# Another order of ScalarE's and VectorE's work in the attention steps of a fused decoder layer

**Trace summary.** The page is one execution under the profiler, slowest core; times in us unless marked ns, Lnnn a source line. Parts: engine busy times, 40 slices in busy tenths (PEclk is TensorE's granted clock), DMA queues, the critical chain, the costliest instruction groups (busy, mean ns, idle before and its releaser), DMA issues. The chain is left out here.

```text
span 423.3 us, 16288 instructions
## 1 busy us (share of the span) xinstructions
PE 403.1 (95%) x5549; PEld 315.7 (75%) x5550; DVE 309.3 (73%) x847; ACT 295.4 (70%) x684; POOL 283.1 (67%) x476
## 2 busy tenths in 40 slices
PE   8989989999999999999999998969989999999997
PEld 5656656666666666666665676959979999999996
DVE  5859989999999999999998877714424434555444
ACT  7558989999999999999998594312213566666651
POOL 8647878888888888878888433665655363444442
PEclk9999999999999999999999999988998999999999
DMA  6154656666766776765444200021223354530001
GB/s 109 40 80 58 94 94 112 113 116 116 131 114 126 122 137 117 140 103 92 57 69 38 30 3 2 27 82 64 76 70 85 72 136 134 139 94 26 29 31 52
DMA packets 176325, 35.22 MB, mean 83 GB/s; under 512 B 145587, under 2 KB 174646, under 8 KB 176256
## 3 DMA queue, kind: packets, MB, share of 16 engines
q1 hardware_dynamic: 71296, 21.43, 23.1%
q10 hardware_dynamic: 102144, 6.81, 15.2%
q0 software_dynamic: 2816, 6.10, 4.1%
HBM read 20.86 MB, written 15.67 MB: 86 GB/s over the span
## 5 line engine op out<-in xcount | busy, mean ns | idle before, releaser
L1709 DVE TENSOR_TENSOR gT<-gT,psum 128x384 f32<-128x384 f32 x66 | 36.5, 553 | 76.7 <-PE psum L919 39.6
L1355 ACT ACTIVATE gT<-psum 128x384 f32<-128x384 f32 x70 | 33.8, 487 | 57.9 <-PE psum L919 26.6
L460 POOL TENSOR_TENSOR k_s<-pT,hmask_sb 128x1024 f32<-128x1024 f32 x32 | 60.9, 1904 | 18.0 <-issue 14.7
L633 POOL DMA_INDIRECT out<-yrow,token x38 | 37.0, 973 | 41.3 <-DVE yrow L1844 30.4
L1026 PE MATMUL psum<-wdn_sb,gT 128*128 (+1 forms) x420 | 60.4, 281 | 2.7 <-DVE rows_all L1723 1.1
L919 PE MATMUL psum<-fhT,wtile 128*128 128x128 f32 x456 | 57.2, 275 | 0.4 <-issue 0.4
L1026 PEld LDWEIGHTS psum<-wdn_sb,gT 128*128 128x128 f32 x420 | 53.7, 196 | 4.9 <-issue 3.3
L919 PE MATMUL psum<-hT_all,wup_sb 128*128 128x128 f32 x384 | 52.4, 285 | 5.1 <-issue 4.1
L919 PEld LDWEIGHTS psum<-fhT,wtile 128*128 128x128 f32 x456 | 53.9, 192 | 0.6 <-issue 0.6
L919 PEld LDWEIGHTS psum<-hT_all,wup_sb 128*128 128x128 f32 x384 | 48.5, 200 | 5.9 <-issue 4.7
L1453 DVE TENSOR_REDUCE mx_s<-psum 128x16 f32<-128x1024 f32 x33 | 40.4, 1224 | 10.9 <-PE psum L672 8.7
(11 more groups left out here) (193 smaller groups left out, 871.6 us busy)
## 6 DMA issues: line engine op xcount, KB each, us to landing
sorted_rows<-nowhere_row SPq DMA_DIRECT2D x38, 130.0 KB, 3.5
ring<-sorted_rows SPq DMA_DIRECT2D x30, 130.0 KB
wup_sb<-in_wup SPq DMA_DIRECT2D x14, 176.0 KB, 2.9
orow<-attention_out SPq DMA_DIRECT2D x31, 64.0 KB
ring<-in_ctxv ACTq DMA_DIRECT2D x60, 32.0 KB, 3.7
cross_keys<-in_ctxk ACTq DMA_DIRECT2D x14, 128.0 KB, 3.3
ring<-cross_keys SPq DMA_DIRECT2D x112, 16.0 KB
rows_all<-in_x ACTq DMA_DIRECT2D x10, 128.0 KB, 3.4
```

The costliest lines, as they stand in the source:

```text
L460: nc.gpsimd.tensor_tensor(k_s[:], pT[:].rearrange("p (b k) -> p b k", b=NB).unsqueeze(2).broadcast_to([P, NB, HG, S]), hmask_sb[:, 0:HG].u ...
L633: pool.indirect_dma_start(out=out, out_offset=bass.IndirectOffsetOnAxis(ap=token[p][:, 0:1], axis=0), in_=yrow[p][:, :], in_offset=None, b ...
L1355: nc.scalar.activation(gT[p][:].rearrange("p c q -> p (c q)"), ps_gate[p][:, 0:CH * P], ACT.Silu).then_inc(sem("f_act"), 1)
L1709: nc.vector.tensor_tensor(g, g, ps_up[k][:, 0:CH * P], ALU.mult).then_inc(sem("f_g"), 1)
```

**Starting point.**

| what | value |
|---|---|
| time, median of 3 | 422.1 us (421.72 to 422.92) |
| the profiled execution: its own time / its span | 425.59 us / 423.3 us |
| PE busy, of the span | 403.1 us (95%) |
| DVE busy | 309.3 us (73%) |
| ACT busy | 295.4 us (70%) |
| POOL busy | 283.1 us (67%) |
| 140 to 160 us: PE, DVE, ACT, POOL busy | 19.97, 19.43, 18.85, 17.23 us of 20 |
| mean granted TensorE clock | 0.987 |

**Task.**

```python
def self_attention(x, Wv, bv, Wo, bo):
    p = jnp.einsum('bsd,ed->bse', x, Wv) + bv
    p = p.reshape(b, s, 16, 8).transpose(0, 2, 1, 3)
    scores = jnp.einsum('bhqd,bhkd->bhqk', p, p) / math.sqrt(8)
    out = jnp.einsum('bhqk,bhkd->bhqd', softmax(scores), p)
    return jnp.einsum('bsd,ed->bse', out.reshape(b, s, 128), Wo) + bo
...
x = x + self_attention(layernorm(x), Wv, bv, Wo, bo)
x = x + cross_attention(layernorm(x), context, context)   # 16 heads, no projections
x = x + experts(layernorm(x))                             # best of 7, and a shared one
```

**Change tried.** In the pipelined steps ScalarE copies the cross output between the two self exponentials rather than behind both, and issues its half of the store of the self output behind the two copies of the self probabilities rather than behind the exponentials. VectorE inverts and normalises the self output between and around the two subtractions of the self scores. In the drain the self maxima, subtractions and exponentials of the last unit come earlier, and TensorE turns that unit ahead of a projection.

```diff
--- before.py
+++ after.py
@@ -937,10 +937,10 @@
             pe.wait_ge(sem("p_pT"), U)
             turn_rows(0)
             turn_back("x", U - 5)
+            turn("s", U - 1, 0)
+            turn("s", U - 1, 1)
             pe.wait_ge(sem("s_onT"), at(U - 3))
             project(U - 3)
-            turn("s", U - 1, 0)
-            turn("s", U - 1, 1)
             pe.wait_ge(sem("r_hTall"), 1)
             turn_rows(1)
             pe.wait_ge(sem("p_v"), U)
@@ -1248,16 +1248,17 @@
                     keys_out(u["proj"])
                 if live("soft_s"):
                     exp("s", u["soft_s"], 0)
-                    exp("s", u["soft_s"], 1)
-                if live("out"):
-                    second_store(u["out"])
                 if live("on_x"):
                     evicted("x", u["on_x"])
+                if live("soft_s"):
+                    exp("s", u["soft_s"], 1)
                 if live("q"):
                     output(u["q"])
                 if live("soft_s"):
                     turned("s", u["soft_s"], 0)
                     turned("s", u["soft_s"], 1)
+                if live("out"):
+                    second_store(u["out"])
                 if live("proj"):
                     values_out(u["proj"])
                 bulk_of_step(t)
@@ -1302,11 +1303,11 @@
                 nc.scalar.copy(lgT[k][0:rows, :], ps_lgT[0:rows, :]).then_inc(sem("r_lgT"), 1)
 
             evicted("x", U - 5)
-            output(U - 3)
             second_store(U - 2)
-            turned_rows(0)
             exp("s", U - 1, 0)
             exp("s", U - 1, 1)
+            output(U - 3)
+            turned_rows(0)
             turned("s", U - 1, 0)
             turned("s", U - 1, 1)
             exp("x", U - 4, 0)
@@ -1555,11 +1556,14 @@
                 mean_variance("s", u["pv_x"] + LAG["q"], u["pv_x"])
                 if live("soft_s"):
                     maxima("s", u["soft_s"])
-                    soften("s", u["soft_s"], 0)
-                    soften("s", u["soft_s"], 1)
                 if live("out"):
                     invert("s", u["out"])
+                if live("soft_s"):
+                    soften("s", u["soft_s"], 0)
+                if live("out"):
                     normalise("s", u["out"])
+                if live("soft_s"):
+                    soften("s", u["soft_s"], 1)
                 if live("st_x"):
                     dve.wait_ge(sem("x_x"), at(u["st_x"]))
                     moments("x", u["st_x"])
@@ -1640,13 +1644,13 @@
 
             mean_variance("s", U, U - 4)
             normalise("x", U - 6)
+            maxima("s", U - 1)
             invert("s", U - 2)
             normalise("s", U - 2)
-            maxima("s", U - 1)
+            soften("s", U - 1, 0)
+            soften("s", U - 1, 1)
             moments_x(U - 6)
             mean_variance("x", 33, U - 6)
-            soften("s", U - 1, 0)
-            soften("s", U - 1, 1)
             maxima("x", U - 4)
             soften_both("x", U - 4)
             residual(U - 3, ps_wo)
```

**After the run.** Slower: a run takes 3.6% more time than it did.

The changed kernel took 437.85 us (median of 10 runs, 435.25 to 440.77), the kernel before 422.51 us beside it (10 runs). The ratio is 1.0361, with a 95% interval of 1.0319 to 1.0403: slower, by about 15 us. The forecast was 448 us, between 434 and 461.

What follows compares the result with a forecast made beforehand. The prediction took the row's way through DRAM to bound the attention steps: a loop of 8.0 us, 1.0 us more than now, in about 27 steps adds 27 us, the rest small, giving 448 us, between 434 and 461.

Steps and rivals of the forecast that it cites:

- The late store closes a loop of one step: Attention stage: transpose, turns, copy's wait, store, read, next transpose follow in a ring, estimated at 8.0 us.
- It binds in about 27 steps: Attention stage: the ring of waits makes each of these steps 1.0 us longer than now, 27 us in all.
- its upper bound: Longest estimate of the ring in the attention stage: 1.35 + 3.6 + 3.6 = 8.5 us.
- The read can be quicker: Row's read from DRAM: issued at 52.38, needed about 0.2 us after 54.54, so 2.4 us or less if PE wasn't late.
- The lower bound of 7.3 us: Shortest estimate of the ring in the attention stage, with a read of 2.4 us or less.
- TensorE waits last for the row already before the change: Before the row's transpose at 153.07 us: PE idles 0.81 us for the row stored and read back through DRAM.
- ScalarE gains by the store's going: ScalarE's stream: its copy no longer stands behind a DMA issue, small, but PE will be waiting for the row anyway.
- The rest of the change is small: Cross output's copy and VectorE's reciprocal and normalisation move into gaps of tenths; the drain's swaps are worth under 1 us.

**Why the prediction was right in direction and range, and wrong in its way.**

The main cause of the measured outcome is the place of ScalarE's half of the store. With it alone put back the changed kernel took 421.08 us against 424.13 before (ratio 0.9926); with it alone moved in the kernel before, 439.89 us (1.0352), as much as the whole change (1.0361). The late store costs time in two ways. Its issue holds up ScalarE's bulk load and the first cross exponential behind it, about 9 us in all by the trace, and TensorE waits longer for the row that the store carries, 5.6 us.

- *The late store closes a loop of one step, transpose, turns, store, read, transpose, of about 8.0 us.* Right as a mechanism: in the changed kernel the chain of waits goes round it in the last steps, in 1.25 + 3.9 + 3.2 us, about 8.3 us.
- *It binds in about 27 steps and costs 1.0 us in each, 27 us.* This is the step that failed. It bound in six of the 29 steps, where TensorE waited 0.9 to 1.5 us for the row, 7.9 us in all; the kernel before had waited 2.3 us in three steps, so the loop added 5.6 us. In the other steps the store took 2.5 to 4.0 us until the read was issued, mostly about 3, and the row came in time within 7.3 us. The forecast took for its upper bound the 3.6 us of one step before, where both halves and two prefills went out at once, and set 8.0 us for every step.
- *The read can be quicker, 2.4 us or less, and the loop then 7.3 us.* Misread. The transpose that this read was for came at 55.62 us and not at about 54.8, and TensorE stood idle for it, in the kernel before:

```profile
55.62 0.33 PE L771 MATMUL psum<-id_sb,orow 128*128 128x128 f32 x1 [1.22 <-DMA orow<-attention_out]
```

So that read, issued at 52.38 us, took 3.2 us. With it the loop comes to 1.35 + 3.6 + 3.2 us, about 8.2 us. The lower bound of 7.3 us, and the middle of 8.0 us taken from it, rested on a misread line of the timeline.
- *TensorE waits last for the row already before the change, 0.81 us in the step looked at.* Misread. The 0.81 us stood at the weight load (PEld), not at the matmul. The cross scores were streaming meanwhile, in the kernel before:

```profile
152.06 1.09 PE L672 MATMUL psum<-ring,qT 64*64 64x512 f32 x8
153.07 0.33 PE L771 MATMUL psum<-id_sb,orow 128*128 128x128 f32 x1
```

They ran to 153.15, past the start of the transpose, so TensorE had no gap before this transpose, nor before most others: of the 29 that follow the first, it stood still before three. Steps with slack for the row don't pay for all of a delay; that is where the forecast of 27 us lost most of its size.
- *ScalarE gains by the store's going, since its copy no longer stands behind the issue; small, and hidden by TensorE's wait for the row.* The issue did go from ahead of the copy, but the forecast didn't ask what would stand behind the issue at its new place. There it delayed the bulk load, and with it the first cross exponential, from 2.45 to 2.77 us behind the transpose, and the steps without a wait for the row grew by as much, from 6.95 to 7.3 us. One more store of that shape at that place, with nothing waiting for its data, cost 2.1% (432.69 against 424.13 us). Of the 3.5% of the store moved alone, 1.4% or about 6 us are then left for the row's way, which agrees with the 5.6 us of idle time in the changed kernel's trace.
- *The rest of the change is small.* Its size was small, but not nothing: 0.7% faster with the store at its old place, and nothing to be seen with the store late.

So the time fell into the range by two terms where one was forecast: the row's loop, which had been put at 27 us and added 5.6 us, and the issue in ScalarE's stream, which had been left out and cost about 9.0 us by the same trace. That the range held was luck: with the row's term alone, at its measured size, the kernel would have taken about 428 us, an estimate from 422.5 + 5.6 us, and lain below it.

The Trainium skill, in "DMA: Bandwidth & Descriptors", section "Issuing engines are not separate DMA queues", says that spreading issues over engines saves only the sequencer's time, "which is usually small relative to the DMA itself". That fits the sizes here (0.61 us to issue, 2.5 us or more to land). But the runs show that this small part cost 2.1% of the kernel where a critical exponential stood behind it.

The Trainium skill, in "DMA: Bandwidth & Descriptors", section "Anatomy of one DMA — SWDGE (gpsimd) path", says that a wait for a semaphore happens on the issuing sequencer before the DMA is dispatched. The trace agrees for SyncE's read in the changed kernel: it was issued at 208.13 us, 0.01 us behind the landing of the later half of the store (203.81 + 4.31). ScalarE's store is late for another reason, its place in the stream: it stands behind the two copies, which wait for TensorE's turns, and went out 1.3 us behind the transpose, though its data were ready at 156.77 us, 2.4 us earlier.

**What to carry to other kernels.**

A DMA issue in a compute engine's stream has two prices, and both belong to its place: what the transfer's reader then waits for, and what stands behind the issue in the stream, above all another issue followed by critical work. When a transfer is moved behind a wait, ask whether its reader stands ahead of that wait in the next step; if so, a loop has been closed, and it costs only what it exceeds the present step by, so measure the slack first. Idle time at a weight load need not be idle time of TensorE, as the 0.81 us here were not: look at the end of the matmul before it.

**What the hardware showed beyond expectation.**

- ScalarE's late store took until the read's issue 2.5 to 4.0 us in the ordinary steps and 3.9 to 4.3 us in the last five, though the DMA engines were less busy there: in the profile's 40 slices their share falls from 5 and 6 tenths to between 3 and 5. It doesn't hang on the engine that issues it: in the kernel whose late half SyncE issued, the store took 3.7 to 4.2 us in the last four of these steps. Why it is slower there stays open, and with it why the loop bound just in these steps.
- The same half of the store, issued by SyncE behind TensorE's turns and behind its own prefills, made 22 of 29 steps 8.0 to 9.7 us long, 18 of them with TensorE waiting for the row, and the kernel 9.1% slower. It went out 1.2 to 3.6 us behind the transpose where ScalarE's went out 1.2 to 1.4 us behind it, and in the step looked at took 4.5 us until the read. How much of the loss is the later issue, how much SyncE's queue and how much the traffic of that moment was not shown.
